# Softmax heads: the rows of negated maxima reach q by DMA through DRAM instead of by a transposition on TensorE

### What is the reference?

```python
def _L1_attn_ref(h, Wqvk, Wo):
    B, S, D, H = (2, 512, 256, 16)
    HD = D // H
    b, s, d = h.shape
    qvk = (h @ Wqvk).reshape(b, s, 3, H, HD)
    q, v, k = (qvk[:, :, 0], qvk[:, :, 1], qvk[:, :, 2])
    scores = jnp.einsum('bshi,bthi->bsth', q, k)
    mask = jnp.where(jnp.arange(s)[None, :] > jnp.arange(s)[:, None], jnp.float32(-jnp.inf), jnp.float32(0.0))
    scores = scores + mask[None, :, :, None]
    scores = scores / math.sqrt(d)
    weights = jax.nn.softmax(scores, axis=2)
    wv = jnp.einsum('bsth,bthi->bshi', weights, v).reshape(b, s, d)
    return wv @ Wo
...
x = L0_attn_x
x = x + 0.5 * _L0_ffn_ref(_layernorm(x, axis=-1), L0_ffn_router_w, ...)
x = x + _L0_attn_ref(_layernorm(x, axis=-1), L0_attn_Wq, ...)
x = x + 0.5 * _L0_ffn_ref(_layernorm(x, axis=-1), L0_ffn_router_w, ...)
x = x + 0.5 * _L1_ffn_ref(_layernorm(x, axis=-1), L1_ffn_W_fc, L1_ffn_W_proj)
x = x + _L1_attn_ref(_layernorm(x, axis=-1), L1_attn_Wqvk, L1_attn_Wo)
x = x + 0.5 * _L1_ffn_ref(_layernorm(x, axis=-1), L1_ffn_W_fc, L1_ffn_W_proj)
return x
```

### Which lines change?

The transposition on TensorE and the copy on VectorE are taken out, with the "turn" items of the plan. `neg_rows` becomes a DRAM tensor. When GpSimd has split a group's maxima, SyncE writes the 128x16 block there element by element, in transposed order, waits until it has landed, and sends two DMAs from DRAM into the rows of `qs`. The lead of the maxima over the scores goes from 40 to 44 tiles.

```diff
@@ heads_plan
-                if turns and turns[0][0] <= pe and not late:
-                    at[i].append((turns[0][1] - period, "turn", turns.pop(0)[2], 0))
-                    pe, cost = pe + 150, 300
-                elif outs and outs[0][0] <= pe and not late:
+                if outs and outs[0][0] <= pe and not late:
...
-                    if cost > full:
-                        turns.append((max(dve, pe + 200) + cost + 1000, period + rel, t // TG))
@@ softmax_heads
-    steps, first, at, ends = heads_plan(G, TG, LAG, 10 * TG)
+    steps, first, at, ends = heads_plan(G, TG, LAG, 11 * TG)
...
-        neg_rows = [s.sb(f"neg_rows{k}", [4 * TG, P], F32R) for k in range(2)]
+        neg_rows = nc.dram_tensor(f"{stage}_neg_rows", (2, 4 * TG, P), F32, kind="Internal").ap()
...
-        zero_set = s.sem("zero_set")
+        zero_set, rows_in, rows_seen = s.sem("zero_set"), s.sem("rows_in"), s.sem("rows_seen")
@@ block.sync
-            def maxima(pair, k, g, place):
-
-                sp.wait_ge(m["a_free"], place + 1 + A_RING)
+            def maxima(pair, k, g):
+
+                n = pair * G + g
+                wait_if(sp, m_in, n * 32)
+                sp.sem_inc(rows_seen, 1)
+                sp.wait_ge(m["parts_done"], n + 3)
+                sp.dma_start(neg_rows[g % 2].rearrange("r p -> p r"),
+                             neg_parts[g % 2][:, :, :, :].rearrange("p h a t -> p (h a t)").bitcast(F32),
+                             allow_slow_non_contiguous=True).then_inc(rows_in, 16)
+                sp.wait_ge(rows_in, pair * (16 * G) + 16 * (g + 1))
                 for h in range(2):
                     dst = qs[k][64 * h + KA:64 * h + KS, g * N:(g + 1) * N]
-                    sp.dma_start(dst.bitcast(F32).rearrange("a (t p) -> a t p", p=P),
-                                 neg_rows[g % 2][2 * TG * h:2 * TG * (h + 1), :].bitcast(F32)).then_inc(m_in, 16)
+                    sp.dma_start(dst.bitcast(F32), neg_rows[g % 2, 2 * TG * h:2 * TG * (h + 1), :]
+                                 .rearrange("(a t) p -> a (t p)", a=2)).then_inc(m_in, 16)
...
-                        if kind == "turn":
-                            maxima(pair + rel, (1 - k) if rel else k, a, ring_base(pair) + places[has_prev, has_next][item])
+                        if ends_group(item):
+                            maxima(pair + rel, (1 - k) if rel else k, b)
@@ block.tensor
-            def turn(pair, g, place, slot):
-
-                pe.wait_ge(m["a_free"], place + 1)
-                pe.wait_ge(m["parts_done"], pair * G + g + 3)
-                pe.transpose(ap[slot][0:4 * TG, 0, 0:P], neg_parts[g % 2][:, :, :, :].rearrange("p h a t -> p (h a t)").bitcast(F32),
-                             core["ident"][:, :]).then_inc(m["a_ready"], 1)
@@ block.vector
-            def rows_out(pair, g, place, slot):
-                dve.wait_ge(m["a_ready"], place + 1)
-                wait_if(dve, m_in, pair * (32 * G) + 32 * g)
-                dve.tensor_copy(neg_rows[g % 2][:, :], ap[slot][0:4 * TG, 0, 0:P]).then_inc(m["a_free"], 1)
```

More of the change, by code:

```diff
@@ L1378, in heads_plan @@
     exp_end, slot_end, seen = [0] * 4, [0, 0], [0] * NS
-    turns, outs, values_end = [], [], {}
+    outs = []
     for period in range(4):
@@ L1568, in _ @@
             for n, item in first_places():
-                if item[0] == "turn":
-                    maxima(0, 0, item[1], n)
+                if ends_group((0, *item)):
+                    maxima(0, 0, item[1] // TG)
             def body(pair, k, half, has_prev, has_next):
@@ L1690, in item_of @@
                     pass_a(pair + rel, (1 - k) if rel else k, a, b, place, slot)
-                elif kind == "turn":
-                    turn(pair + rel, a, place, slot)
                 else:
@@ L1866, in item_of @@
                     reduce(pair + rel, a, b, place, slot)
-                elif kind == "turn":
-                    rows_out(pair + rel, a, place, slot)
                 else:
```

### What does the profiler show before the change?

The page is one execution under the profiler, slowest core; times in us unless marked ns, Lnnn a source line. Parts: engine busy times, 40 slices in busy tenths (PEclk is TensorE's granted clock), DMA queues, the critical chain, the costliest instruction groups (busy, mean ns, idle before and its releaser), DMA issues. The chain is left out here.

```text
span 3791.1 us, 73263 instructions
## 1 busy us (share of the span) xinstructions
PE 3320.7 (88%) x26777; PEld 2143.9 (57%) x26777; DVE 2441.4 (64%) x3453; ACT 1991.2 (53%) x3904; POOL 1050.3 (28%) x848
## 2 busy tenths in 40 slices
PE   4999889995999809858399999999999999999786
PEld 3899789994899707745133434443334343435575
DVE  6333345546343346884478888888788888882688
ACT  2355422222355405532067777777677778776453
POOL 1666533312665564630100000000000000000464
PEclk8999989996999958989589999999999999999798
DMA  5355410000355430004110100000000000000000
GB/s 197 116 172 173 149 31 25 23 3 24 119 176 172 135 98 1 0 14 176 34 27 10 26 11 23 15 22 15 19 19 15 23 15 23 2 2 4 28 17 22
DMA packets 121526, 206.04 MB, mean 54 GB/s; under 512 B 18832, under 2 KB 76048, under 8 KB 120720
## 3 DMA queue, kind: packets, MB, share of 16 engines
q1 hardware_dynamic: 108944, 168.56, 13.8%
q0 software_dynamic: 12288, 33.57, 2.8%
HBM read 127.61 MB, written 73.92 MB: 53 GB/s over the span
## 5 line engine op out<-in xcount | busy, mean ns | idle before, releaser
L1838 DVE TENSOR_REDUCE soft4h_top<-soft4h_ap 128x2 f32<-128x1024 f32 (+3 forms) x1152 | 1270.1, 1133 | 254.0 <-PE soft4h_ap L1650 164.6
L1796 ACT ACTIVATE soft4h_p<-soft4h_st 128x512 f32<-128x512 f32 (+3 forms) x2304 | 1173.8, 560 | 376.7 <-PE soft4h_st L1713 196.4
L1713 PE MATMUL soft4h_st<-soft4h_qs,soft4h_ks 50*128 50x512 f32 (+3 forms) x2304 | 785.8, 442 | 3.1 <-issue 3.1
L1650 PE MATMUL soft4h_ap<-soft4h_ks,soft4h_qs 48*128 48x512 f32 (+3 forms) x2304 | 721.8, 446 | 67.4 <-DMA soft4h_ks<-soft_qk_parts 42.2
L1745 PE MATMUL soft4h_op<-soft4h_p,soft4h_vh 128*17 128x256 f32 (+1 forms) x8704 | 711.1, 381 | 8.8 <-ACT soft4h_op_sb L1806 7.3
L1713 PEld LDWEIGHTS soft4h_st<-soft4h_qs,soft4h_ks 50*128 50x128 f32 x2304 | 340.4, 186 | 489.5 <-ACT soft4h_p L1796 361.3
L637 DVE TENSOR_TENSOR experts_h<-experts_h 128x512 fp32r<-128x512 f32 x248 | 212.0, 868 | 403.7 <-ACT experts_h L611 403.7
L1650 PEld LDWEIGHTS soft4h_ap<-soft4h_ks,soft4h_qs 48*128 48x128 f32 x2304 | 319.6, 190 | 126.4 <-DVE soft4h_top L1838 74.1
L558 PE MATMUL experts_yp<-moe_first,experts_h 128*128 128x256 f32 x1984 | 366.0, 283 | 0.0
L775 POOL TENSOR_TENSOR spikes_h<-spikes_h 128x512 fp32r<-128x512 f32 x128 | 267.1, 2112 | 217.8 <-ACT spikes_h L757 217.8
L1745 PEld LDWEIGHTS soft4h_op<-soft4h_p,soft4h_vh 128*17 128x17 f32 x8704 | 151.6, 95 | 293.0 <-ACT soft4h_p L1796 148.8
(11 more groups left out here) (238 smaller groups left out, 5002.4 us busy)
## 6 DMA issues: line engine op xcount, KB each, us to landing
moe_raw<-in_up SPq DMA_DIRECT2D x48, 512.0 KB, 3.6
moe_raw<-in_dn SPq DMA_DIRECT2D x48, 512.0 KB, 5.9
experts_xr<-slots_x SPq DMA_DIRECT2D x46, 512.0 KB, 4.5
slots_y<-moe_xn SPq DMA_DIRECT2D x46, 512.0 KB
soft_qk_parts<-soft4p_parts SPq DMA_DIRECT2D x32, 512.0 KB, 2.7
soft4h_qs<-soft_qk_parts SPq DMA_DIRECT2D x384, 32.0 KB
slots_x<-route_blank SPq DMA_DIRECT2D x23, 512.0 KB, 13.7
soft4h_ks<-soft_qk_parts SPq DMA_DIRECT2D x128, 64.0 KB
```

The costliest lines, as they stand in the source:

```text
L1650: return pe.matmul(ap[slot][:, h, 0:width], qs[k][b:b + KA, t * P:(t + 1) * P], ks[k][b:b + KA, c * N:c * N + width], start=True, stop=c ! ...
L1713: mm = pe.matmul(bank[h][:, lo:N], ks[k][b:b + KS, kt * P:(kt + 1) * P], qs[k][b:b + KS, g * N + lo:(g + 1) * N], start=True, stop=not dia ...
L1796: act.activation(p[i % P_RING][:, h, lo:N], st[(2 * i + h) % ST_RING][:, lo:N], ACT.Exp, scale=SCALE).then_inc(m["exp_done"], 1)
L1838: dve.reduce_max(top[g % 2][:, :, t % TG, c:c + 1], ap[slot][:, :, 0:width], AX_X).then_inc(m["a_free"], 1)
```

### How fast was the old version?

| | |
|---|---|
| time, median of 3 | 3792.78 us (3790.02 to 3810.64) |
| time of the profiled execution | 3793.0 us |
| its span | 3791.1 us |
| mean granted TensorE clock | 0.933 |
| PE / DVE / ACT / POOL busy over the span | 88% / 64% / 53% / 28% |

### What happened to the run time?

| | before | after |
|---|---|---|
| time, median of 4 | 3799.94 us (3790.02 to 3810.64) | 3883.25 us (3870.57 to 3907.73) |
| profiled execution | 3793.0 us | 3873.85 us |
| its span | 3791.1 us | 3871.9 us |
| mean granted TensorE clock | 0.933 | 0.907 |

A forecast was written before the change was run, and what follows sets the result against it. TensorE was taken to bound the kernel; 18 us of transpositions plus 13 of refilled slots less 4 for the prologue gave 27 us less, taken as 25, with 0 for the added transfers: 3768 us, range 3746 to 3830.

The forecast's parts named there:

- TensorE is the limit, a microsecond less on it is close to a microsecond less of time: From 2300 to 2500 us TensorE is busy 196.42 of 200 us, so a microsecond less there saves nearly one.
- The saving, forecast as 27 us and taken as 25: 18 us of TensorE transpositions removed, plus 13 for refilled slots, less 4 for the prologue; some lost to ScalarE's waits.
- The term for the plan: About one more maxima tile per group beside a score product, 64 times 0.2 = 13 us; longer prologue costs 2 to 4.
- The chain of transfers takes some 15 us, there are 17 us of room, it just fits: Last group of a pair: scatter, landings and issues take 15 us; about 13 steps of 1.37 us give 17 us.
- the 9.5 us: Estimated time of one group's scatter of 2,048 four-byte elements, as 128 packets an engine.
- the 74 ns: Time per packet on queue q1, from 19,342 packets taking 6.0% of 16 engines' 1500 us.
- The chain fits and costs nothing: The 64 added scatters and the second transfer behind each fit the room before the first score, adding no time.
- The other outcome that I named, 3832 us: Four-byte packets take 150 ns, chain 25 us, TensorE waits 8 us in each of 8 pairs; slower by over 0.5%: 0.32.

### Why was the prediction wrong: the small writes stop engines that don't wait for them?

**The main cause.** The forecast was 3768 us, with a range of 3746 to 3830 us. The changed kernel took 3883.25 us against 3799.94 us, because in each of 64 groups it writes 2,048 elements of 4 bytes one by one into DRAM. While such a write is on its way, about 11 us, VectorE, ScalarE or TensorE now and then stand 1 to 6 us without waiting for any producer; and after many of these stops TensorE's granted clock falls to its lower level, 0.50, for 3 to 44 us at a time. Two runs show it from both sides. The changed kernel with 128 writes of 64 bytes in place of the 2,048 elements took 3750.79 us, 132 us less. The kernel before, with nothing but such a write of 2,048 elements added that nobody waits for, took 3964.11 us, 171 us more.

**How the loss is made up.** The profiled execution of the changed kernel is 121.4 us longer than that with 64-byte writes (spans of 3871.9 and 3750.5 us; by the medians it is 132 us). Both do 26,713 matmuls, but TensorE is busy for 3375.8 us against 3290.7, 85.1 us more, and idle for 496.1 us against 459.8, 36.3 us more. So 70% of the loss is the same work done slower and 30% is waiting. The granted clock bears this out: from 1925 us to the end of the softmax heads it stood at 0.50 for 205 us in the changed kernel and for 27 us with 64-byte writes, and half of the 178 us between them is 89 us. The Trainium skill, "TensorE: Matmul & The Clock Gate", section "HAM oscillation — how this bites in real kernels", says that a wait for data can throw the engine back to half rate, so that the work after it starts slowly. The trace agrees, though TensorE waited here for VectorE: 54 matmuls in 10 us at 0.50 after a stop of 2.0 us, against 124 at 1.00 ahead of it.

**"TensorE is the limit, a microsecond less on it is close to a microsecond less of time": held in kind.** From the kernel before to the changed one with 64-byte writes TensorE's busy time fell by 30.0 us (3320.7 to 3290.7) and the span by 40.6 us (3791.1 to 3750.5): the time fell with it, and 10.6 us of idle time went besides.

**The saving, forecast as 27 us and taken as 25: right in kind, too small.** With the small writes out of the way the change saves 42 us (ratio 0.9884, interval 0.9859 to 0.9909, that is 35 to 53 us). The 64 transpositions were 18.1 us of TensorE. The term for the plan, 13 us for slots that it refills less 4 us for the longer prologue, was 9 us and would have to be about 24. In the profiled executions the part beyond the transpositions shows as 12 us of busy time (30.0 less 18.1) and 10.6 us of idle time. No run had the plan alone, so what in it brings them stays open.

**"The chain of transfers takes some 15 us, there are 17 us of room, it just fits": held, by a wrong way.** From the issue of the small writes to that of the transfers into `qs` it took 11.2 us, and another 1.2 us or so until they landed; the score products waited 0.4 us for rows between 2100 and 3300 us. But the 9.5 us came from 128 packets an engine at 74 ns, the mean of a queue of mostly larger packets. What the trace has is this, for one group's writes issued at 2102.78 us (DMA activity from 2102.7 to 2114 us in 40 slices, and the packets, MB and share of 16 engines of the queue of all the kernel's own transfers and of one of the instruction queues):

```profile
DMA  0002777700000000000000000000000000000200
...
q1 hardware_dynamic: 2064, 0.01, 8.2%
q8 instruction: 1, 0.02, 0.6%
```

8.2% of 16 engines' 11.3 us over 2,064 packets are 7 ns each, and they are over in under 2 us. The other 8 us until the landing show no packet of theirs; the one busy slice near the end is a packet of instructions. So the 74 ns was ten times off for these packets, and the flight is made of something that the packets' own time does not hold. Lengthening the way was harmless: with each group's block written five times in 64-byte writes, one after another, 8.9 us from the first to the transfers into `qs`, the kernel took 3748.32 us, and 3750.79 us with one.

**"The chain fits and costs nothing": the step that failed.** The sum had 0 us for the added transfers, and they cost 132 us. I asked only who waits for the transfer, and found that nobody does. I took a DMA off the critical path to be free, apart from its own length. It was not: engines that had all their inputs were stopped while it was in flight, and TensorE's clock fell after the stops. The other outcome that I named, 3832 us, had packets of 150 ns and TensorE waiting 64 us for late rows; such waits came to 0.4 us from 2100 to 3300 us. The kernel did become slower, but not in that way, and the time lay above even that.

**Which small transfers were dear.** The Trainium skill, "DMA: Bandwidth & Descriptors", under "Rules for kernel authors", says that a strided last dimension becomes one descriptor per element; the trace agrees, with 2,064 packets around one group's 2,048 elements. The Trainium skill, "DMA: Bandwidth & Descriptors", under "Specifications", gives 512 bytes as the least size for full rate and says that below it the DMA engine reads, modifies and writes. The runs agree for 4-byte writes into DRAM, but the line lay elsewhere here: 64-byte writes landed in 1.5 us and cost nothing. Reading 2,048 elements of 4 bytes a group from DRAM, which went into SBUF as 2,048 packets of 4 bytes, cost nothing either (3790.57 us against 3794.42).

**What stays open.** By which path the small writes stop the engines. One candidate is the fetching of instructions, which uses the DMA engines: at the turn of the loop over the pairs, where every kernel has instruction packets in its trace, TensorE stood 7.5 us in the changed kernel with small writes in flight, and 3.0 to 3.7 us in all others, none of which had such a write in flight at that moment. The Trainium skill, "Runtime: NRT & Kernel Launch", section "Instruction fetch mechanics", says that each sequencer streams its code in 16 KiB blocks by a DMA queue of its own; the trace agrees on the blocks, 33 packets for 0.54 MB on queue q8 from 2000 to 2400 us in the kernel before, but the profile lists two instruction queues, q8 and q14, and not one for each engine. Against this candidate, at 12 of the changed kernel's 19 stops no instruction packet starts within 2.5 us of their end, and at 2982 us all three engines stood and went on within 1 us of each other, so the fetch can't be shown to be all of it.

Three more things were not tried. Whether the recording of the profile itself plays a part. Whether 4-byte writes far apart in DRAM cost as much: in all these kernels the 128 partitions' elements of one column lie side by side in DRAM, 512 bytes together, so it may be the sharing of an address range and not the size that is dear. And where between 4 and 64 bytes the price ends. Open too is why the same writes cost 171 us in the plan before and 132 us in the new one.

### What carries over to other kernels?

A DMA that nobody waits for can still cost time. Don't write element by element into DRAM beside a tuned stage without measuring it: 2,048 elements written cost 171 us over 64 groups, and 2,048 read cost nothing. Here the transposition is better left to TensorE. Writing the block in its own order and letting the transfer back go by elements would be the other way; no run tried it in this kernel, and the runs with 64-byte writes left the transposition out. When a stage ends later though its engines have less to do, look first at the granted clock in short stretches, then at the last thing that happened before it fell; an idle time whose releaser was over long ago is a mark that something outside the program's waits is at work. To tell such a cost from a bad plan, add the suspected transfer alone to the old kernel and take it alone out of the new one.

### What did the runs show of the hardware that I had not expected?

- A write of 2,048 elements of 4 bytes into DRAM has its packets recorded within 2 us and lands after 10 to 11 us. With 1,024 elements the landing came 1.9 us earlier, with 256 another 1.0 us, so most of the flight is not by the element. 2,048 elements read from DRAM landed after 3.0 us.
- The price was far from proportional: 63, 162 and 171 us for 256, 1,024 and 2,048 elements in each of 64 groups, and none for 128 writes of 64 bytes. The first of these is well apart from the other two; those two are within each other's spread.
- Packets of instructions can take longer beside the small writes. From 2000 to 2400 us those of queue q8, 16 KB each, took 0.6% of 16 engines' 400 us for 33 packets in the kernel before, 1.2 us each, and 0.8% for 29 packets with scatters of 1,024 elements, 1.8 us each:

```profile
q8 instruction: 33, 0.54, 0.6%
```

```profile
q8 instruction: 29, 0.48, 0.8%
```

But with 2,048 elements, the dearest kernel, they took 0.5% for 29 packets in that stretch, 1.1 us each, so this mean does not go with the price. Taken from 1860 to 3400 us, the 16 KB packets that started within 11.5 us of the issue of a scatter took 1.6 us each with 2,048 elements, 2.9 with 1,024 and 2.5 with 256, and the others 1.1 us; with the 64-byte writes and with the reads it was 1.1 us in both parts.

- In the case at 2113 us a stop of 2.0 us on TensorE was followed by some 20 us at the lower clock, some 10 us of work lost, so that the stop's own length was the smaller part of its price. Not every stop is followed by a fall: after that at 2354 us, 1.0 us long, the clock stayed up.
